# Split f32r channel sums, a reordered head and end, and a small transfer issued by ScalarE, in a fused group-norm, 1x1-convolution and gating kernel

## The diff under test

- The sum over the partitions: ScalarE copies the row block `sqsum` into `ss_hi` (f32r), VectorE writes the rest into `ss_lo`, and TensorE sums each with a column of ones in f32r. The sums stand ahead of plane 1 of step 2 and plane 0 of step 4, where they stood ahead of plane 2 of step 2 and plane 1 of step 3.
- The transfer that turns the variances (`turn_var`) is taken from SyncE's program; ScalarE issues it behind `ln_var`. Some other transfers are issued a step later, one normalisation moves from step 5 to step 6, and a weight turn of the second job moves to another plane.
- The head: the statistics of the first image and the work on the first weight are put in another order on VectorE, ScalarE and TensorE.
- The end: ScalarE copies the spread means from PSUM into `xs`, in the order of the columns, and VectorE reads that copy. The last image's six output planes are gated four on VectorE and two on ScalarE (three and three before), and stored by a transfer for each plane, those of ScalarE from its own queue.

```diff
...
     if n > 0 and fast(n - 1):
-        found += [(2, 2, ("ln0", n - 1)), (3, 1, ("ln1", n - 1))]
+        found += [(2, 1, ("ln0", n - 1)), (4, 0, ("ln1", n - 1))]
     if r == 5:
...
-            def turn_var(n, tile):
...
-                sp.wait_ge(ln_read, 2 * fasts(n) + tile + 1)
-                sp.dma_start(lnv[:, tile, :], bc[0:1, tile, :]).then_inc(v_turned[tile], 16)
...
                     if n > 0 and fast(n - 1):
-                        if k == 2:
-                            turn_var(n - 1, 0)
                         if k == 3:
                             store_rstd(n - 1, 0)
-                            turn_var(n - 1, 1)
                             spread_rstd(n - 1, 0)
-                        if k == 4:
+                        if k == 5:
                             store_rstd(n - 1, 1)
...
-            for o in range(T):
-                if o < HALF:
-                    sp.wait_ge(out_ready, T * (B - 1) + o + 1)
-                else:
-                    sp.wait_ge(out2_ready, o - HALF + 1)
-                for tile in range(TILES):
-                    sp.dma_start(out_v[B - 1, :, o:o + 1, tile * TOK:(tile + 1) * TOK],
-                                 grp[:, place(PAIRS - 1, "Yb"), tile, o:o + 1, :]).then_inc(end_stored, 16)
+            for o in range(END_DVE):
+                sp.wait_ge(out_ready, T * (B - 1) + o + 1)
+                sp.dma_start(out_v[B - 1, :, o, :].rearrange("p (a n) -> p a n", a=TILES),
+                             grp[:, place(PAIRS - 1, "Yb"), :, o, :]).then_inc(end_stored, 16)
             wait_stored(sp, B - 1)
-            sp.wait_ge(end_stored, 16 * T * TILES)
+            sp.wait_ge(end_stored, 16 * T)
...
                 claim("small", ln_read, 2 * fasts(n) + tile + 1)
-                pe.wait_ge(sq_used, 4 * fasts(n) + tile + 3)
-                nc.tensor.matmul(small[0:1, :], ones[:, 0:1], sqsum[:, tile, :], start=True, stop=True).then_inc(ln_made, 1)
+                pe.wait_ge(ss_high, 2 * fasts(n) + tile + 1)
+                nc.tensor.matmul(small[0:1, :], ones_r[:], ss_hi[:], start=True, stop=False)
+                pe.wait_ge(ss_low, 2 * fasts(n) + tile + 1)
+                nc.tensor.matmul(small[0:1, :], ones_r[:], ss_lo[:], start=False, stop=True).then_inc(ln_made, 1)
...
                 mm.then_inc(wt_ready, 1)
+            gx_sum(0, 0)
+            gx_sum(0, 1)
             for m in range(2):
...
                 nc.tensor.matmul(small[:, 0:1], ones[:], wmean[:, 8 + m:9 + m], start=True, stop=True).then_inc(b_made, 1)
-            gx_sum(0, 0)
-            gx_sum(0, 1)
             for n in range(JOBS):
...
+            def ln_high(n, tile):
...
+                act.wait_ge(sq_used, 4 * fasts(n) + tile + 3)
+                wait(act, ln_made, 2 * fasts(n) + tile)
+                nc.scalar.activation(ss_hi[:], sqsum[:, tile, :], ACT.Copy).then_inc(ss_high, 1)
...
                                      scale=1.0 / C).then_inc(ln_read, 1)
+                act.wait_ge(ln_read, 2 * fasts(n) + tile + 1)
+                act.dma_start(lnv[:, tile, :], bc[0:1, tile, :]).then_inc(v_turned[tile], 16)
...
                             square(n - 1, 3)
+                            ln_high(n - 1, 0)
                         if n == 0:
...
                             ln_var(n - 1, 0)
+                            ln_high(n - 1, 1)
                         if r == 2 and q > 0:
...
                     if k == 3:
-                        if late:
-                            ln_var(n - 1, 1)
                         high(n, 4)
...
                         high(n, 5)
+                        if late:
+                            ln_var(n - 1, 1)
                         copy_out(n, 1)
...
                             square(n - 1, 3)
-                    if r == 4 and k in (2, 3):
-                        ln_var(n - 1, k - 2)
+                            ln_high(n - 1, 0)
+                    if r == 4 and k == 2:
+                        ln_var(n - 1, 0)
+                        ln_high(n - 1, 1)
                     if k == 3:
                         high(n, 3)
+                    if r == 4 and k == 4:
+                        ln_var(n - 1, 1)
                     if r == 4 and k in (4, 5):
...
                 act.dma_start(vec[:, n, :], v.rearrange("(p t) -> p t", p=P)).then_inc(vec_loaded, 16)
-            for tc in range(HALF + 1):
+            for tc in range(T):
                 take_row(tc)
             high_w1(0)
-            for tc in range(HALF + 1, T):
-                take_row(tc)
-            high_w1(1)
             prep(0, 0)
             high(0, 0)
+            high_w1(1)
             high(0, 1)
...
                     job_plain(n)
+            act.wait_ge(mean_made, 1)
+            act.wait_ge(xstat_ready, 12 * B)
+            nc.scalar.activation(xs[:, 0:C].rearrange("p (j t) -> p t j", t=T),
+                                 products[:].rearrange("p a b -> p (a b)")[:, 0:C].rearrange("p (t j) -> p t j", t=T),
+                                 ACT.Copy).then_inc(mean_copied, 1)
             act.wait_ge(gate_ready, B)
-            for o in range(HALF, T):
+            for o in range(END_DVE, T):
                 t = grp[:, place(PAIRS - 1, "Yb"), :, o, :]
...
                     .then_inc(out2_ready, 1)
+                act.wait_ge(out2_ready, o - END_DVE + 1)
+                act.dma_start(out_v[B - 1, :, o, :].rearrange("p (a n) -> p a n", a=TILES), t).then_inc(end_stored, 16)
...
                 dve.wait_ge(sq_ready, 4 * fasts(n) + no + 1)
-                if first:
-                    wait(dve, ln_made, 2 * fasts(n) + tile - 1)
                 part = sq[:, no % 2]
...
+            def ln_low(n, tile):
...
+                dve.wait_ge(ss_high, 2 * fasts(n) + tile + 1)
+                wait(dve, ln_made, 2 * fasts(n) + tile)
+                nc.vector.tensor_tensor(ss_lo[:], sqsum[:, tile, :], ss_hi[:].bitcast(F32), ALU.subtract) \
+                    .then_inc(ss_low, 1)
...
                 low(n, 2)
+                t_sum(n, 3)
                 s_sum1(2, "S3", "W11", "W21", ALU.subtract)
...
                     if k == 2:
+                        if late:
+                            ln_low(n - 1, 0)
                         t_sum(n, 3)
...
                     if k == 3:
+                        if late:
+                            ln_low(n - 1, 1)
                         if r == 0:
...
                             normalise(n - 1, 1)
-                            normalise(n - 1, 2)
                     if k == 6:
                         add(n, 1)
+                        low(n + 1, 0)
                         if late:
+                            normalise(n - 1, 2)
                             normalise(n - 1, 3)
-                        low(n + 1, 0)
                         if r == 0:
...
                     if k == 3:
-                        if r == 5:
+                        if r == 4:
+                            ln_low(n - 1, 1)
+                        else:
                             gn_var(1, im)
...
+            x_stats_here(0, 0)
             centre1(0)
-            x_stats_here(0, 0)
+            x_stats_here(0, 1)
             centre1(1)
+            x_stats_here(0, 2)
             centre1(2)
-            x_stats_here(0, 1)
-            centre1(3)
-            low_w1(0)
             dve.wait_ge(vec_loaded, 8 * 16)
...
                 nc.vector.reduce_sum(wmean[:, 8 + m:9 + m], bias[m], AX.X).then_inc(bstep, 1)
+            x_stats_here(0, 3)
+            gn_mean_x(0)
+            centre1(3)
             centre1(4)
-            x_stats_here(0, 2)
             centre1(5)
+            gn_spread(0, 0)
+            low_w1(0)
+            gn_var(0, 0)
             for m in range(2):
...
                 nc.vector.tensor_scalar(bias[m], bias[m], mean, None, ALU.add).then_inc(bstep, 1)
-            x_stats_here(0, 3)
-            gn_mean_x(0)
-            s_sum1(0, "S1", "W21", "W22", ALU.add)
-            low_w1(1)
-            gn_spread(0, 0)
-            gn_var(0, 0)
-            s_sum1(1, "S2", "S1", "W11", ALU.subtract)
             gn_shift(0)
...
             low(0, 0)
+            low_w1(1)
+            nc.vector.tensor_copy(ones_r[:], ones[:, 0:1])
             t_sum(0, 1)
...
             t_sum(0, 2)
-            t_sum(0, 3)
+            s_sum1(0, "S1", "W21", "W22", ALU.add)
+            s_sum1(1, "S2", "S1", "W11", ALU.subtract)
             job_first()
...
                                     se[:, 0, :].unsqueeze(2).to_broadcast([P, T, P]), ALU.mult).then_inc(diag_ready, 1)
-            dve.wait_ge(mean_made, 1)
+            dve.wait_ge(mean_copied, 1)
             dve.wait_ge(end_loaded, 16)
-            spread = products[:].rearrange("p a b -> p (a b)")[:, 0:C].rearrange("p (t j) -> p t j", t=T)
             for r in range(T):
-                row = lw_all[:, r, :].rearrange("p (j t) -> p t j", t=T)
```

(18 more changed lines are left out.)

## The program it belongs to

```python
def conv_block(x, W1, b1, g1, beta1, W2, b2, g2, beta2, W3, b3):
    h = jnp.transpose(x, (0, 2, 3, 1))
    h = jnp.einsum('bhwc,oc->bhwo', h, W1) + b1
    h = gelu(_layernorm(h, g1, beta1))        # over the 768 channels, eps 1e-6
    h = jnp.einsum('bhwc,oc->bhwo', h, W2) + b2
    h = gelu(_layernorm(h, g2, beta2))
    h = jnp.einsum('bhwc,oc->bhwo', h, W3) + b3
    return jnp.transpose(h, (0, 3, 1, 2))

def gate_block(x, W, b):
    x_se = x.mean(axis=(2, 3))
    x_se = jnp.einsum('bc,oc->bo', x_se, W) + b
    return x * clip(x_se / 6 + 0.5, 0, 1)[:, :, None, None]

x = x + conv_block(_gn(x), ...)               # _gn: group norm, 32 groups
x = x + gate_block(_gn(x), W, b)
```

## The kernel as it stood

| What | Value |
|---|---|
| time, median of 3 runs | 2401.62 us (2398.53 to 2402.31) |
| the profiled execution: time, span | 2401.93 us, 2400.2 us |
| mean granted TensorE clock | 0.985 |
| TensorE matmul busy | 2292.6 us (96%) |
| VectorE busy | 1856.8 us (77%) |
| ScalarE busy | 1371.5 us (57%) |
| GpSimd busy | 107.1 us (4%) |
| the 128x512 matmuls at L657, L659, L660 | x3168 each, mean 396, 391 and 390 ns |
| chain that ended last | PE 47%, issue 32%, DVE 9%, DMA 6%, ACT 3% |

### Profiler output for the unedited kernel

The page is one execution under the profiler, slowest core; times in us unless marked ns, Lnnn a source line. Parts: engine busy times, 40 slices in busy tenths (PEclk is TensorE's granted clock), DMA queues, the critical chain, the costliest instruction groups (busy, mean ns, idle before and its releaser), DMA issues.

```text
span 2400.2 us, 26315 instructions
## 1 busy us (share of the span) xinstructions
PE 2292.6 (96%) x9876; PEld 1823.3 (76%) x9876; DVE 1856.8 (77%) x2208; ACT 1371.5 (57%) x1480; POOL 107.1 (4%) x108
## 2 busy tenths in 40 slices
PE   5879999999999999999999999999999999999995
PEld 4668787777877777777887778777787777877784
DVE  7888678787787878786878768787678787787755
ACT  4667535764367724776356753577535774377721
POOL 0000000000000000000000000000000000000000
PEclk8989999999999999999999999999999999999998
DMA  6687757657577657765587465956757766577642
GB/s 233 217 296 247 261 182 294 232 205 278 173 264 252 245 196 260 249 247 200 195 302 257 176 217 196 343 195 217 266 186 286 242 224 250 205 268 262 221 147 105
DMA packets 175086, 557.55 MB, mean 232 GB/s; under 512 B 32496, under 2 KB 40944, under 8 KB 141680
## 3 DMA queue, kind: packets, MB, share of 16 engines
q1 hardware_dynamic: 149808, 508.65, 59.1%
q10 hardware_dynamic: 25152, 47.21, 5.5%
HBM read 483.94 MB, written 71.74 MB: 232 GB/s over the span
## 4 chain that ended last, share of the span: by engine, by line
PE 47%; issue 32%; DVE 9%; DMA 6%; ACT 3%; POOL 2%; SPq 0%; ACTq 0%; POOLq 0%; DVEq 0%
PE products L657 16%; PE products L659 15%; PE products L660 15%; DMA xs<-in_x 3%; DMA bc<-r_dram 2%; DVE grp L1058 2%; POOL scal L966 1%; PE small L571 1%; DMA r_dram<-scal 1%; DVE grp L1072 1%; DVE a_lo L998 1%; DVE ystat L1081 1%; DVE grp L1024 1%; ACT grp L704 1%; ACT a_hi L727 1%
## 5 line engine op out<-in xcount | busy, mean ns | idle before, releaser
L657 PE MATMUL products<-a_hi,wr 128*128 128x512 f32 x3168 | 1254.8, 396 | 40.2 <-DVE grp L1033 20.2
L659 PE MATMUL products<-a_hi,wr 128*128 128x512 f32 x3168 | 1238.4, 391 | 0.0
L660 PE MATMUL products<-a_lo,wr 128*128 128x512 f32 x3168 | 1237.0, 390 | 0.0
L657 PEld LDWEIGHTS products<-a_hi,wr 128*128 128x128 f32 x3168 | 597.9, 189 | 227.5 <-issue 95.8
L998 DVE TENSOR_TENSOR a_lo<-grp,a_hi 128x1536 fp32r<-128x1536 f32 x288 | 505.3, 1754 | 317.3 <-ACT a_hi L727 310.0
L727 ACT ACTIVATE a_hi<-grp 128x1536 fp32r<-128x1536 f32 x288 | 426.8, 1484 | 512.0 <-DVE grp L1024 278.0
L660 PEld LDWEIGHTS products<-a_lo,wr 128*128 128x128 f32 x3168 | 597.4, 189 | 126.4
L659 PEld LDWEIGHTS products<-a_hi,wr 128*128 128x128 f32 x3168 | 597.9, 189 | 118.5
L743 ACT ACTIVATE grp<-grp,vec 128x512 f32<-128x512 f32 x384 | 284.2, 804 | 191.7 <-DVE grp L1058 191.6
L1058 DVE TENSOR_TENSOR grp<-grp,bc 128x1536 f32<-128x1536 f32 x128 | 220.9, 1751 | 70.6 <-DMA bc<-r_dram 70.5
L704 ACT ACTIVATE grp<-products,vec 128x512 f32<-128x512 f32 x384 | 235.0, 679 | 2.3 <-PE products L660 2.0
(11 more groups left out here) (100 smaller groups left out, 564.3 us busy)
## 6 DMA issues: line engine op xcount, KB each, us to landing
wr<-w_dram SPq DMA_DIRECT2D x249, 1152.0 KB, 8.7
grp<-in_x SPq DMA_DIRECT2D x64, 768.0 KB, 12.9
grp<-in_x SPq DMA_DIRECT2D x32, 1536.0 KB, 13.4
out<-grp ACTq DMA_DIRECT2D x60, 768.0 KB, 7.4
xs<-in_x SPq DMA_DIRECT2D x42, 512.0 KB, 8.5
bc<-r_dram SPq DMA_DIRECT2D x64, 256.0 KB, 5.1
xs<-in_L_conv_W SPq DMA_DIRECT2D x35, 384.0 KB, 14.5
sq<-in_L_conv_W SPq DMA_DIRECT2D x32, 384.0 KB, 12.7
```

Source lines behind the costliest of these rows:

```text
L657: nc.tensor.matmul(acc, hi, a_hi[:, a, c, :], start=(fresh and c == 0), stop=False, skip_group_check=True)
L659: nc.tensor.matmul(acc, lo, a_hi[:, a, c, :], start=False, stop=False, skip_group_check=True)
L660: mm = nc.tensor.matmul(acc, hi, a_lo[:, a, c, :], start=False, stop=(c == HALF - 1), skip_group_check=True)
```

## Expected

TensorE, busy 96% of the span, was taken to bound the kernel where most of the change acts: 2401.6 - 44 (sums) - 3 (head) - 2.5 (end) + 4 (new waits) = 2356 us, range 2346 to 2371.

## On the chip

Change in run time: +3.3%.

The changed kernel took 2479.9 us (2477.77 to 2481.09), the kernel before 2400.86 us beside it: a ratio of 1.0329, with a 95% interval of 1.0311 to 1.0347. It is slower by 79 us, where 2356 us was forecast.

A forecast was written before the change was run, and what follows sets the result against it.

The forecast's parts named there:

- TensorE bounds the kernel where the change acts, so its saving lies on the path that sets the end: Channel sums: TensorE, busy 96% of the span, sets the end, so 44 us saved on it shortens the kernel.
- a sum costs 1.15 us, and 0.46 us after: TensorE's channel sums: two f32r matmuls replace one f32 matmul, saving 0.7 us in each of 64, 44 us in all.
- what is added lies off that path; I take back 4 us: VectorE's subtraction (0.69 us) and ScalarE's copy per sum lie off TensorE's path; some TensorE waits in fast jobs cost 4 us.
- the variance transfer only changes a latency that ends before it is needed: Variance transfer moved to ScalarE's queue: its changed latency ends before normalisation needs it; no time was charged.
- Head and end: Head: first products wait for less, 3 us saved. End: faster gate rows minus a ScalarE copy, 2.5 us saved.
- The rival: At each sum the second matmul waits 0.85 us for VectorE in dense jobs; 54 us return, 2406 us; slower given 0.02.

## Review

### Why the prediction was wrong

The forecast was 2356 us, a gain of 45 us that came almost whole from cheaper sums on TensorE. Measured were 2479.9 us against 2400.9 us, a loss of 79 us.

**The main cause.** The second, third and fourth job of each pair were taken to be paced by TensorE, since it was busy for 96% of the time. The second and third are paced just as closely by the in-order programs of ScalarE and VectorE, and the fourth in part, and the change made those programs later in three ways. The runs put a number on each, from the kernel before upwards:

- with only the new order of the work, the head and the end (f32 sum, transfer on SyncE) the kernel took 2425.4 us, 27 us over the 2398.6 us of the kernel before;
- with the split sums on top, 2444.5 us: 19 us more, though TensorE has 45 us less to do;
- with the variance transfer issued by ScalarE on top, 2479.9 us: 35 us more.

These are steps in one order. Alone, on the kernel before, the issuer cost 10 us and the split 10 us (with its second sum nine product matmuls later, as one buffer for the high part asks); each cost more behind the others. The first number covers several moves at once (the first sum earlier, the second sum and a normalisation later), less what the head and the end gave, and which of them costs how much stays open.

**Step: "TensorE bounds the kernel where the change acts, so its saving lies on the path that sets the end".** This failed. With a one-matmul f32r sum on the kernel before, TensorE had 59 us less to do and the other engines no more, and the time fell by 0.7% (interval 0.5% to 0.9%), 16 us. Jobs 2 and 3 of a pair were then longer by about 1 us, job 4 gave 1.0 of the 1.8 us by which its two sums were cheaper, and job 5 gave 1.7 us. A busy share of 96% said that TensorE seldom waited, and not how much later the other engines' work may come before it does.

**Step: "a sum costs 1.15 us, and 0.46 us after".** Right in size: without a wait the two matmuls add 0.46 us to the stream. 0.7 us times 64 was a correct saving of TensorE's time and not of the kernel's.

**Step: "what is added lies off that path; I take back 4 us".** This is the term that was mis-sized most: with the savings counted in full (44 us, and 6 us of head and end as measured), about 129 us stood against them. The later second sum and what had to move with it were in no term. In jobs 2 to 4 TensorE waited for the split's operands, and step 2 took 10.0 us on average where it takes 6.7 us in job 5. Here are VectorE and ScalarE around the first sum, in job 3 of the fourth pair (step 2 begins at 1067.31 and TensorE is at the sum at 1069.35):

```profile
1067.96 2.14 DVE L1061 TENSOR_TENSOR sqsum<-sqsum,sq 128x512 f32<-128x512 f32 x3
1070.25 1.76 DVE L1014 TENSOR_TENSOR a_lo<-grp,a_hi 128x1536 fp32r<-128x1536 f32 x1
1071.92 0.69 DVE L1073 TENSOR_TENSOR ss_lo<-sqsum,ss_hi 128x512 fp32r<-128x512 f32 x1
...
1069.47 1.46 ACT L714 ACTIVATE sq<-grp 128x1536 f32<-128x1536 f32 x1
1070.85 0.61 ACT L730 ACTIVATE ss_hi<-sqsum 128x512 fp32r<-128x512 f32 x1
```

The place of the sum had been moved nine product matmuls (2.0 us) earlier, and the sum of squares is done only at 1070.1. ScalarE is then still in a square of its own and ends its copy at 1071.46: this is TensorE's first wait, of 2.09 us. VectorE makes a low part until 1072.0 and ends the subtraction at 1072.6: this is the second, of 0.68 us, and the low part makes 0.55 us of it. The trace of the kernel before held all of this, in job 4 of the fourth pair, which starts at 1075.74:

```profile
1081.21 2.13 DVE L1047 TENSOR_TENSOR sqsum<-sqsum,sq 128x512 f32<-128x512 f32 x3
1083.49 1.76 DVE L998 TENSOR_TENSOR a_lo<-grp,a_hi 128x1536 fp32r<-128x1536 f32 x1
...
1082.72 1.47 ACT L717 ACTIVATE sq<-grp 128x1536 f32<-128x1536 f32 x1
```

VectorE ended the sum of squares 7.6 us into the job, and the new place of the sum is 8.2 us into it. ScalarE's square ends at 8.5 us and VectorE's low part at 9.5 us, with a copy of 0.61 us and a subtraction of 0.69 us still to come behind them.

**But the time does not hang on the wait at the sum alone.** A count of waits by place would have called it a cost of 80 us (3.3 us in each of 24 jobs). With the first sum moved to step 3 these waits were gone and the kernel took 2484.7 us; with the variance transfer on SyncE as well, the same move made it 21 us slower. The wait came again in steps 4 and 5, at the copies out of PSUM. With the f32 sum in the changed kernel, which spares ScalarE the copy and VectorE the subtraction, the time fell by 24 us (one run) though TensorE had 45 us more to do.

**Step: "the variance transfer only changes a latency that ends before it is needed".** The latency did stay (6.1 us on ScalarE's queue, 6.5 us on SyncE's, for the second transfer of the third job), and the move still cost 35 us. The issue and the wait ahead of it hold ScalarE's program for 0.6 us. In the third job two stores of 768 KB then go out at the same time as a spread of 256 KB and a weight load of 1152 KB, and not 0.7 us ahead of them as with SyncE's transfer; they take 8.8 us on average in place of 5.7 us, and ScalarE may not write the next result over the stored block until they have landed. Step 4 of that job took 10.6 us, and 6.5 us with the transfer on SyncE. That the issuer costs 35 us is measured; that it does so through these stores is read from the traces, where the slow landings go with the short lead in eleven kernels. The Trainium skill, page "DMA: Bandwidth & Descriptors", section "Issuing engines are not separate DMA queues", says that transfers issued by different engines run on the same 16 DMA engines and interleave there; the trace agrees, as the transfer is no faster on the other queue and the stores slow down when they are issued beside SyncE's loads.

**A cost that was not in the sum at all: TensorE's clock.** The granted clock (a share of full speed) fell at several of the waits. Each row has a stretch in us from the start and its length, the busy us of TensorE, its weight loads, VectorE, ScalarE and GpSimd, then the granted clock, the busy share of the DMA engines and GB/s:

```profile
1060.00:1070.00 10.00, 8.40 (x36) 6.68 (x36) 9.32 (x9) 8.40 (x10) 0.00 (x0) 1.00 0.62 241
1073.00:1076.00 3.00, 3.00 (x10) 2.35 (x9) 2.93 (x4) 1.88 (x3) 0.00 (x0) 0.62 0.00 0
1095.20:1098.50 3.30, 3.10 (x8) 2.50 (x9) 0.00 (x0) 3.30 (x7) 0.57 (x1) 0.58 0.02 1
```

The second stretch follows the wait at the first sum, the third the wait for the store. There TensorE ran for the most part at the lower of its two levels, 1.2 GHz, and product matmuls started 0.43 us apart and not 0.23. Behind the first 180 us an interval of 0.41 to 0.45 us occurs 16 times in the kernel before and 128 times in the changed one: 112 times 0.2 us is 22 us, an estimate of the clock's part in the 79. The Trainium skill, page "TensorE: Matmul & The Clock Gate", section "What's actually happening", says that the array's clock is cut to 1.2 GHz when it has been idle and released by activity; the trace agrees. The kernel before with the one-matmul sum shows 85 such intervals, by the same estimate 14 us more than without it, so part of the 43 us that it gave back of its 59 went there.

**Head and end.** The first product matmul came 4.6 us earlier (33.3 us, 37.9 before; 3 us were forecast). From the last step's end to the kernel's end passed 29.7 us in place of 31.2 (2.5 us were forecast, 1.5 came): the six rows fell from 1.49 to 0.95 us each as read from the profile, but VectorE waited 4.6 us for ScalarE's copy of 1.5 us and TensorE's sums ahead of it, where it had waited 3.0 us for the sums alone.

**The rival.** The strongest way to the other side was named as VectorE being late with the second matmul's operand, at 2406 us, 4 us over the kernel before; for a clearly slower kernel the forecast gave 2% and no way. The place was right in part: of the 55 us that TensorE waited at the sums, 24 us were for VectorE's subtraction and 31 us for ScalarE's copy, the first matmul's operand. Its price was taken as one subtraction and its signals, 0.85 us a sum; the wait was 3.3 us in each of 24 sums, clock and all, and no way had the order of the work or the issuer in it. What stays open is whether two buffers for `ss_hi` and `ss_lo`, which would let the second sum stand where it was, make the split pay; that was not tried.

### What to carry to other kernels

A saving on an engine that is 96% busy is worth its size only in stretches where the other engines' programs have slack; look, in each kind of job, how long before its use the last operand of each matmul was ready, and test it by taking the engine's time away with nothing added. A wait that goes away when its consumer is moved may come again at the next one, so judge by the time and not by the wait. Count an issue on a compute engine as time of that engine, and look at what it pushes behind or beside the large transfers that follow.

### What was not expected of the hardware

A hold of 0.6 us on the issuing engine went with two 768 KB stores taking 8.8 us in place of 5.7, issued beside a spread and a weight load and not 0.7 us ahead of them. Single short waits of TensorE, also where it was busy before and behind, often went with a stretch at 1.2 GHz: 10 of the changed kernel's 18 such stretches behind the first 180 us begin at the waits of a first sum, which are 1.9 to 2.9 us together. It has 68 us at that level there, and the kernel before 7.
